# Graph layers 1 to 3: one loop of 830 (tile, node range) steps over a ring of 16 gathered tiles, in place of 782 tile steps and 48 boundary products

### What is the reference?

```python
dst = minimum((6250 * uniform(100000) ** 2.0).astype(int32), 49999)   # sorted; src follows
h = relu(layernorm(x)); x = x + attention(h, Wq, Wk, Wv, Wscale, src, dst)       # layer 0, plus h inside
h = relu(layernorm(x)); x = x + leaky(segment_sum(norm * (h[src] + (h[src] * h[dst]) @ W1.T + b1), dst))
h = relu(layernorm(x)); x = x + relu(segment_sum((h @ W2[rel])[src] * w * sigmoid(gate[src, rel]), dst))
h = relu(layernorm(x)); x = x + h + segment_sum((h @ W3[rel])[src], dst)
```

### What does the change do?

Passes 1 to 3 take 830 steps, one for each pair of a tile and a node range that it touches. Gathered rows go straight into a ring of 16 tiles, where the product reads them at an address loaded into a register; ScalarE's copy of each tile goes, except for the tiles that SyncE fetches. TensorE loads at each step the number of landed tiles that it needs, ScalarE at each tile the number of steps after which a slot is free. The boundary products, their one-hots and adds go, with the tables for them at the start. In layer 2 the update of X and the statistics come after the pass; in layer 3 the pass sums on top of X + h, and the output is stored from the sums when all adds are done. Node tables are laid out with a partition's rows together, and the source numbers are turned accordingly. In the last ten packs of layer 0, five one-hot packs move from ScalarE to GpSimd, and the weighing comes ahead of the adds. The diff, cut to its core:

```diff
-STEPS = EDGE_TILES + EXTRA
+STEPS = PASS_TILES + EXTRA
+HELD = 2 * RING
...
+LATE = range(PACKS - LAG + 1, PACKS, 2)
...
-        code_d = dram("code_d", (EDGE_TILES * P,), I32)
+        code_d = dram("code_d", (EDGE_TILES, 2 * P), I32)
...
+        held_at = idx0[0:1, :]
+        freed = col[0:1, 0, :].bitcast(I32)
+        hold = rows[:, 0:HELD * (F + 1)].rearrange("p (r f) -> p r f", f=F + 1)
...
-            link(v.tensor_copy(R[:, :, 0:2, :], RI[:, :, 0:2, :]))
-            link(v.scalar_tensor_tensor(R[:, :, 2, :], RI[:, :, 1, :], float(RELS), RI[:, :, 2, :],
+            link(v.tensor_copy(R[:, :, 0, :], RI[:, :, 0, :]))
+            link(v.tensor_scalar(RI[:, :, 0, :], RI[:, :, 1, :], 7, None, ALU.arith_shift_right))
+            link(v.tensor_scalar(R[:, :, 1, :], RI[:, :, 1, :], float(NODE_TILES), None, ALU.mult))
+            link(v.scalar_tensor_tensor(R[:, :, 1, :], RI[:, :, 0, :], 1.0 - float(P * NODE_TILES), R[:, :, 1, :],
+                                        ALU.mult, ALU.add))
+            link(v.scalar_tensor_tensor(R[:, :, 2, :], R[:, :, 1, :], float(RELS), RI[:, :, 2, :],
                                         ALU.mult, ALU.add), "rows")
-            link(v.scalar_tensor_tensor(RI[:, :, 2, :], RI[:, :, 1, :], float(RELS), RI[:, :, 2, :],
-                                        ALU.mult, ALU.add), "code")
+            link(v.tensor_copy(RI[:, :, 1:3, :], R[:, :, 1:3, :]), "code")
 
             link(v.tensor_copy(endsf, ends[:]))
...
-            v.wait_ge(s_scratch, 16 * 5)
-            link(v.tensor_copy(winb[:], winb_i[:]))
...
+            def step_tables():
+
+                link(v.tensor_tensor(needed[:], needed[:], win0[:], ALU.subtract))
+                link(v.tensor_scalar(needed[:], needed[:], float(PASS_TILES), None, ALU.min))
+                v.wait_ge(s_scratch, 16 * 4)
+                link(v.tensor_tensor(freed[:, 0:EDGE_TILES - 1], freed[:, 0:EDGE_TILES - 1], win[:, 1:EDGE_TILES], ALU.add))
...
+                alone = g > PACKS + 1
+                if alone and d < PACKS:
+                    weigh(d)
...
+                if 0 <= d < PACKS and not alone:
                     weigh(d)
...
-            def sum_pass(g, n, width, weighted, after=()):
-
-                v.wait_ge(s_zeroed, n + 1)
-                staged(v, PASS_TILES, RING, [(AHEAD, lambda s, k, r: build(s, k, g["summed"], g["onehot"], weighted)),
-                                             (0, add(width, g))], {0: windows})
-                v.wait_ge(g["added"], PASS_TILES)
-                add_extra(width, g, after)
+            def sum_pass(g, width, weighted):
+
+                staged(v, STEPS, RING, [(AHEAD, lambda s, k, r, *tile: build(s, k, g["summed"], g["onehot"], *tile)),
+                                        (0, add(width, g))], {0: windows, **({AHEAD: tiles_of} if weighted else {})})
+                v.wait_ge(g["added"], STEPS)
...
+            sum_pass(gr2, F, True)
+            p2_x(0, TILES)
+            for b in range(BATCHES):
+                if b + 1 < BATCHES:
+                    p2_x((b + 1) * TILES, min(TILES, NODE_TILES - (b + 1) * TILES))
+                p2_stats(b * TILES, min(TILES, NODE_TILES - b * TILES), b + 1)
...
-            def final(at, n, turn):
-                v.wait_ge(gr3["added"], turn + (PASS_TILES - 1))
-                to = X[:, bass.ds(at, n), :]
-                v.tensor_tensor(to, to, SUMS[:, bass.ds(at, n), 0:F], ALU.add).then_inc(s_final, 1)
...
-            def gather(q, table, width, freed, written):
+            def gather(q, table, width, written):
 
                 def body(s, k, r):
                     if k in ASSISTED:
                         return
-                    for free in freed:
-                        reuse(g, free, s, RING)
                     for d, n in written:
                         g.wait_ge(d, n)
                     g.wait_ge(q["idx"], gathers_before(k, r) + 1)
                     waited()
-                    g.indirect_dma_start(ring[:, k % RING, 0:width], None, table,
+                    g.indirect_dma_start(hold[:, (k + 1) % HELD, 0:width], None, table,
                                          bass.IndirectOffsetOnAxis(ap=idx[:, k % RING:k % RING + 1], axis=0)).then_inc(q["rows"][k % RING], 16)
                 staged(g, PASS_TILES, ROUND, [(0, body)])
...
+            for b in LATE:
+                for s in range(b * PACK, (b + 1) * PACK):
+                    g.wait_ge(att["summed"], s - RING + 1)
+                    waited()
+                    g.tensor_scalar(onehot[:, s % RING, :], iota_row[:], near[:, s:s + 1], None,
+                                    ALU.is_equal).then_inc(att["late"], 1)
...
+            def released(q, s):
+
+                if isinstance(s, int) and s < HELD:
+                    return
+                a.wait_ge(q["summed"], a.value_load(freed[0:1, bass.ds(s - HELD, 1)], min_val=1, max_val=STEPS))
+
             def index(q, kind):
 
                 def body(s, k, r):
                     if k in ASSISTED:
                         return
+                    released(q, s)
                     slot_free(a, q["rows"][k % RING], slot_uses(k, r))
                     a.activation(idx[:, k % RING:k % RING + 1], col[:, kind, bass.ds(s, 1)], ACT.Copy).then_inc(q["idx"], 1)
                 return body
 
-
-
-            keep_regs = [a.alloc_register(f"keep{k}") for k in range(RING)]
-
-            def keep_slots(s, n):
-                a.reg_load(keep_regs[0:n], keep_at[0:1, bass.ds(s, n)])
-                return [a.snap(r, min_val=0, max_val=NODE_TILES - 1) for r in keep_regs[0:n]]
-
-            def keep(q, where, width, done):
-
-                def body(s, k, r, at):
-                    rows_in = landed(a, q, k, r, width)
-                    at_least(a, done, s)
-                    a.activation(where[:, bass.ds(at, 1), 0:width], rows_in.rearrange("p (a f) -> p a f", a=1),
-                                 ACT.Copy).then_inc(done, 1)
+            def landed(q, width):
+
+                def body(s, k, r):
+                    if k not in ASSISTED:
+                        a.wait_ge(q["rows"][k % RING], 16 * (slot_uses(k, r) + 1))
+                        a.sem_inc(q["kept"], 1)
+                        return
+                    n = ASSISTED.index(k)
+                    released(q, s)
+                    a.wait_ge(s_helped[n], LANDED * (r + 1 + q["turn"] * len(range(n, ASSISTS, len(ASSISTED)))))
+                    a.activation(hold[:, (k + 1) % HELD, 0:width], helped[:, n, 0:width], ACT.Copy).then_inc(q["kept"], 1)
+                    a.wait_ge(q["kept"], s + 1)
...
-            def sum_pass(g, hot, width):
-                def gathered(s, k, r):
+            def sum_pass(g, width):
+                def gathered(s, k, r, at):
                     t.wait_ge(g["onehot"], s + 1)
-                    rows_in = landed(t, g, k, r, width)
+                    t.wait_ge(g["kept"], t.value_load(needed[0:1, bass.ds(s, 1)], min_val=1, max_val=PASS_TILES))
                     at_least(t, g["added"], s - RING + 1)
-                    t.matmul(ps[k % RING][:, 0:width], onehot[:, k % RING, :], rows_in, start=True, stop=True).then_inc(g["summed"], 1)
-
-                staged(t, PASS_TILES, ROUND, [(0, gathered)])
-                t.wait_ge(g["kept"], PASS_TILES)
-                t.wait_ge(s_extra_hot, hot)
-                extra_products(g, width, onehot_x, lambda i, j, at: keep_g[:, bass.ds(at[i], 1), 0:width].rearrange(
-                    "p a f -> p (a f)"), {0: kept})
+                    t.matmul(ps[k][:, 0:width], onehot[:, k, :], hold[:, bass.ds(at, 1), 0:width].rearrange("p a f -> p (a f)"),
+                             start=True, stop=True).then_inc(g["summed"], 1)
+
+                staged(t, STEPS, RING, [(0, gathered)], {0: held_in})
...
-                    sp.dma_start(table[bass.ds(s * P, P), :], staged_rows[:, k, :]).then_inc(d["stored"][k], 16)
+                    sp.dma_start(table[:, bass.ds(s, 1), :].rearrange("p a f -> p (a f)"), staged_rows[:, k, :]).then_inc(d["stored"][k], 16)
...
-            t1 = t1_d.rearrange("(t p) f -> p t f", p=P)
+            t1 = t1_d.rearrange("(p t) f -> p t f", p=P)
...
+            sp.wait_ge(gr3["added"], STEPS)
+            cuts = [NODE_TILES // 4 * k for k in range(4)] + [NODE_TILES - 1]
+            for a, b in zip(cuts, cuts[1:]):
+                sp.dma_start(tiles[:, a:b, :], SUMS[:, a:b, 0:F]).then_inc(s_out, 16)
+            sp.dma_start(out[full:N, :], SUMS[0:NTAIL, NODE_TILES - 1, 0:F]).then_inc(s_out, 16)
```

More of the change, by code:

```diff
@@ L63 @@
 AHEAD = 4
-VSLOTS = 4
 UNROLL = 32
@@ L164, in slot_uses, with made_late @@
     return r * len(same) + sum(j < k for j in same)
+def made_late(g):
+    return sum(h <= g for h in LATE)
 def slot_free(eng, sem, r):
@@ L206, in graph_layers @@
         span = sb("span", [P, MAIN * PACK * QVW])
-        col = sb("col", [P, 4, STEPS])
+        col = sb("col", [P, 4, EDGE_TILES])
```

(151 more changed lines are left out.)

65 lines of the change are left out of this document (9 added, 56 removed).

### What does the profiler show before the change?

How to read it: one execution, slowest core, us unless ns; L and a number is a source line. 1 busy time by engine, 2 the same in 40 slices (tenths; PEclk the granted TensorE clock), 3 DMA queues, 4 the chain that set the end, 5 groups by cost and what they waited for, 6 DMA issues and landing times.

```text
span 4492.5 us, 96156 instructions
## 1 busy us (share of the span) xinstructions
PE 2868.4 (64%) x9766; PEld 2024.6 (45%) x9766; DVE 2393.5 (53%) x7799; ACT 1698.1 (38%) x6590; POOL 3100.0 (69%) x3305
## 2 busy tenths in 40 slices
PE   5566676766646666666677666666668666666665
PEld 4456565655534444444444444444444344444444
DVE  6577777777644444444475444444446444444444
ACT  3244444444443333333374333333333333333332
POOL 3777777777457777777634777777772677777775
PEclk9687768777655555555587555555558655555555
DMA  4555555555232222222224222222224322222222
GB/s 142 135 137 136 137 135 136 137 136 136 53 75 55 55 55 55 55 55 55 47 113 146 55 55 55 55 55 55 55 54 175 98 55 55 55 55 55 55 55 69
DMA packets 209802, 376.56 MB, mean 84 GB/s; under 512 B 68123, under 2 KB 130333, under 8 KB 209262
## 3 DMA queue, kind: packets, MB, share of 16 engines
q0 software_dynamic: 114240, 265.85, 24.1%
q1 hardware_dynamic: 95022, 105.77, 7.9%
HBM read 304.28 MB, written 67.09 MB: 83 GB/s over the span
## 4 chain that ended last, share of the span: by engine, by line
PE 32%; DMA 24%; issue 21%; DVE 9%; POOL 8%; DVEq 3%; ACT 1%; POOLq 1%; ACTq 0%; SPq 0%
PE ps L1389 21%; DMA span<-t_d,idx 21%; POOL span L945 7%; PE ps L1415 2%; PE ps L1330 2%; DMA span<-qv_d,idx 2%; PE ps L1416 2%; PE ps L1288 2%; DVE onehot L552 2%; DVEq L445 1%; DVE SUMS L676 1%; POOL rows L945 1%; PE ps L1354 1%; POOL span L933 1%; DVE SUMS L725 1%
## 5 line engine op out<-in xcount | busy, mean ns | idle before, releaser
L933 POOL DMA_INDIRECT span<-t_d,idx x2304 | 2175.1, 944 | 848.9 <-PE ps L1389 449.5
L1389 PE MATMUL ps<-span,onehot 128*128 128x128 f32 (+1 forms) x4692 | 1788.5, 488 | 1125.1 <-issue 647.5
L1389 PEld LDWEIGHTS ps<-span,onehot 128*128 128x128 f32 x4692 | 1170.1, 311 | 1744.5 <-issue 1091.8
L1044 ACT ACTIVATE rows<-span 128x128 f32 (+1 forms) x2346 | 728.0, 310 | 1903.6 <-DMA span<-t_d,idx 1849.5
L725 DVE TENSOR_TENSOR SUMS<-SUMS,ps 128x128 f32 (+1 forms) x2346 | 678.8, 289 | 1269.9 <-PE ps L1389 1253.1
L552 DVE TENSOR_SCALAR onehot<-iota_row,col 128x128 f32<-128x128 f32 x2346 | 747.5, 319 | 366.7 <-PE ps L1389 354.7
L945 POOL DMA_INDIRECT span<-qv_d,idx x672 | 641.8, 955 | 209.9 <-issue 190.4
L1330 PE MATMUL ps<-work,onehot 128*128 128x133 f32 x1664 | 373.3, 372 | 197.1 <-DVE SUMS L676 173.8
L1053 ACT ACTIVATE onehot<-iota_row,near 128x128 f32<-128x128 f32 x832 | 303.0, 396 | 381.1 <-PE ps L1330 371.9
L1028 ACT ACTIVATE idx<-col 128x1 int32 (+1 forms) x2304 | 427.8, 187 | 3.0
L1330 PEld LDWEIGHTS ps<-work,onehot 128*128 128x128 f32 x1664 | 309.2, 261 | 243.2 <-DVE SUMS L676 204.5
(11 more groups left out here) (204 smaller groups left out, 1690.6 us busy)
## 6 DMA issues: line engine op xcount, KB each, us to landing
span<-t_d SPq DMA_DIRECT2D x3584, 0.5 KB
t_d<-rows SPq DMA_DIRECT2D x98, 512.0 KB, 2.6
span<-t_d,idx POOLq DMA_INDIRECT x2304
span<-t_d SPq DMA_DIRECT2D x1792, 0.5 KB
work<-near_d SPq DMA_DIRECT2D x208, 128.0 KB, 3.3
span<-qv_d,idx POOLq DMA_INDIRECT x672
qv_d<-rows SPq DMA_DIRECT2D x49, 132.0 KB, 1.7
rows<-qv_d,idx POOLq DMA_INDIRECT x160
```

The lines of the kernel that those rows point to most:

```text
L933: g.indirect_dma_start(ring[:, k % RING, 0:width], None, table, bass.IndirectOffsetOnAxis(ap=idx[:, k % RING:k % RING + 1], axis=0)).then_ ...
L1044: a.activation(where[:, bass.ds(at, 1), 0:width], rows_in.rearrange("p (a f) -> p a f", a=1), ACT.Copy).then_inc(done, 1)
L1389: t.matmul(ps[k % RING][:, 0:width], onehot[:, k % RING, :], rows_in, start=True, stop=True).then_inc(g["summed"], 1)
```

### What were the times without the change?

| what | before |
|---|---|
| time, median of 3 | 4500.95 us (4499.67 to 4503.18) |
| profiled execution: its own time / its span | 4494.36 us / 4492.5 us |
| busy: PE, DVE, ACT, POOL | 2868.4, 2393.5, 1698.1, 3100.0 us |
| granted TensorE clock, mean | 0.601; in the passes 0.50 |
| first gather of layer 0 / first gather of pass 1 | starts at 119.9 / 1271.7 us |
| last add of the 782 steps, pass 1 / 2 / 3 | starts at 2234.0 / 3371.9 / 4466.8 us |
| 48 boundary products, pass 1 | 12.89 us of PE |
| last store of the table of layer 1 | 6.91 us from issue to landing |

### What happened to the run time?

The edit cost 3.5% of the run time.

The changed kernel took 4657.18 us (median, 4654.96 to 4659.54) against 4500.4 us of the kernel before: 1.035 times, 95% interval 1.0338 to 1.0362. The profiled execution's span was 4653.1 us against 4492.5 us.

| stretch, us | before | changed | difference |
|---|---|---|---|
| start to the first gather of pass 1 | 1271.7 | 1263.1 | -8.6 |
| first gather to last add, passes 1, 2, 3 | 962.2, 961.9, 962.9 | 1032.8, 1031.8, 1031.2 | +208.8 |
| last add of pass 1 to first gather of pass 2 | 176.0 | 162.7 | -13.3 |
| last add of pass 2 to first gather of pass 3 | 131.9 | 116.7 | -15.2 |
| last add of pass 3 to the end | 25.7 | 14.8 | -10.9 |

A forecast was written before the change was run, and what follows sets the result against it. The prediction took GpSimd's gathers, about 1.25 us each, to bound the passes; terms of -13, -10, -8, -6, -6 and -4 us summed to about -47, giving 4453 us, range 4432 to 4480.

The forecast's parts named there:

- TensorE's step: In passes 1 to 3, TensorE's 830 steps must take 1.157 us each; estimated 0.8 to 1.0 us, under GpSimd's pace.
- The passes are bound by the gathers: In the three passes, 768 gathers at about 1.25 us each make some 960 us a pass, their number unchanged.
- a deeper ring gives nothing back: Inside a pass, a deeper ring and fewer waits on GpSimd were to give back next to nothing.
- A load of 12 words: On TensorE's step: a 12-word load took 0.847 us, so some 0.1 us was put down for a step's one word.
- the loop's own loads: In TensorE's pass loop: with these loads included, a step was estimated at 0.8 to 1.0 us.
- Two steps back to back: On TensorE in the kernel before: two such steps took 1.20 us, used to estimate the new step.
- The strongest way to the other side: TensorE's or VectorE's step reaches 1.25 us, a pass 1037 us, time near 4685 us; slower by over 0.2% had chance 0.10.
- The ends: Behind the last adds of passes 1, 2 and 3, savings of 13, 10 and 8 us.
- The start and layer 0: Before pass 1: -6 us for table work, -6 for overlapped weighing at layer 0's end, -4 for layer 1's table store.
- The sum of -47 us: Over the whole kernel: the forecast savings at the start, layer 0's end, layer 1's table store and behind the passes.

### Why was the prediction wrong?

The forecast was 4453 us, and the kernel took 4657 us. The main cause is one term, TensorE's step. The forecast put a step at 0.8 to 1.0 us, under the 1.157 us that 768 gathers of 1.25 us leave to each of 830 steps. It measured 1.24 us, so a pass took 1032 us instead of 962, three times 70 us. What filled it is TensorE's own instruction queue: register loads, range checks and the loop's jump, one after the other. The slow steps freed the slots of the ring late, and so the gathers started late. With only the one-word loads of a step gathered into one load per eight steps, and their range checks left out, the same kernel took 4457.5 us, 0.9891 times the kernel before on the same chip (0.9875 to 0.9908). ScalarE's one-word loads gathered in the same way left it at 4659 us.

Point by point:

- The passes are bound by the gathers, at 1.25 us each, and a deeper ring gives nothing back. Right for the kernel before: the gathers started every 1.249 us through all three passes, and a further register load on each of TensorE's steps there, 0.30 us, left the time at 1.0005 times (0.9995 to 1.0014). It held again where TensorE's loads were gathered: the gathers again started every 1.25 us.
- A load of 12 words took 0.847 us, so some 0.1 us were put down for the one word of a step. This is the step that failed. One word took 0.303 us, and the load comes with a range check and gaps: 0.65 us of the queue from its start to the wait behind it. A load has a large fixed part (0.303 us for one word, 0.602 us for eight, 0.847 us for twelve), which dividing a long load by its words hides.
- With the loop's own loads a step was put at 0.8 to 1.0 us. The second half of the same miss: 1.06 us from step to step, and 1.36 us more at each turn of the eight-step loop for the jump, the load of eight slot numbers and their register work. Unrolling the loop to 112 steps alone brought 4558 us.
- Two steps back to back were read from the end of a pass of the kernel before, 1.20 us for both. The reading is right, and the second product ended only 0.43 us after the first (at 2232.05 and 2231.62 us). But that is the pace of the array, and no register load stood in the queue between the two. With the loads gathered, steps of the new loop that waited for nothing lay 0.47 us apart.
- The strongest way to the other side was named as register loads and waits in sequence that bring TensorE's or VectorE's step to 1.25 us, a pass to 1037 us and the time to 4685 us. That is what happened, at 1.24 us and 1032 us, and a slower kernel was given a chance of 0.10. The engine is TensorE: with VectorE's loop left as it was and TensorE's loads alone gathered, the loss was gone. The waits on TensorE's queue count only as instructions of it: in the records none of them lasted.
- The ends: -13, -10 and -8 us behind the passes were forecast, -13.3, -15.2 and -10.9 came. In the second, 3 of the 5 us more are an operation of VectorE that no longer stands behind a fill of the sums by GpSimd (below). The start and layer 0 were to give 16 us and gave 8.6: the first gather of layer 0 came 3.5 us earlier, its gathers took 3 us longer, and the stretch from its last gather to pass 1 got 7.9 us shorter. The sum of -47 us stands beside a measured -48; that it comes so close is luck in part, as the misses of its terms cancel.

Why a short load is dear on this engine can be read in its queue. 0.03 us after the first weight load of a product had started (1705.437 us) the queue was at the next step's register operation (1705.466), before the product's second half began (1705.602); after the start of a one-word load it took 0.36 us to the next instruction (1705.659 and 1706.021). The Trainium skill (Perfetto Trace Analysis, Per-engine timelines) says that the sequencer is free for the next instruction once it has pushed an engine instruction to the wait queue, but that an instruction of the sequencer's own has to execute first. The trace agrees by those two numbers. So the queue's own work adds up from step to step, though TensorE's matmuls were busy for only 64 of 100 us. Of the 0.65 us, 0.36 are the load and 0.29 the check behind it.

### What carries over to other kernels?

When a change puts register loads, range checks or register waits into a loop, add up the queue's step by itself, from one load of the same number of words and one turn of the same loop, and compare it with the pace of the engine that bounds the loop; busy time won't show it. Load many words at once and use them from registers over several steps: here one load of eight words (0.59 us) in place of eight loads of one with their checks (0.65 us of queue each, in one round of the loop) turned 1.035 times the time before (1.0338 to 1.0362) into 0.9891 times (0.9875 to 0.9908). A cost that one loop hides in its slack can be all of the loss in another that has more steps at the same pace.

### What did the runs show of the hardware that was not expected?

A register load's time is not in proportion to its words on TensorE's queue: 0.303 us for one, 0.602 us for eight, 0.847 us for twelve. On ScalarE's queue one word took 0.278 us.

A fill by GpSimd held one kind of VectorE operation and not another. Timeline of the kernel before, at the end of layer 2, where GpSimd clears the sums:

```profile
3398.79 5.53 POOL L952 MEMSET SUMS<- 128x6517 f32 x1 [30.13 <-DVE X L849]
```

```profile
3400.84 0.21 DVE L530 TENSOR_TENSOR ln<-ln 128x49 f32<-128x49 f32 x1
3401.09 3.28 DVE L531 TENSOR_SCALAR ln<-ln 128x49 f32<-128x49 f32 x1
```

The changed kernel, which doesn't clear the sums there:

```profile
3508.93 0.19 DVE L506 TENSOR_SCALAR ln<-ln 128x49 f32<-128x49 f32 x1
```

The operation with one tensor took 3.28 us and ended at 3404.37, with the fill (3398.79 + 5.53 = 3404.32); alone it took 0.19 us. The operation with two tensors ahead of it ran beside the fill in 0.21 us. At the end of layer 0, where GpSimd clears the sums in both kernels, the operation with one tensor took 4.29 us before and 4.63 us as changed and ended within 0.05 us of the fill each time. The Trainium skill (SBUF — State Buffer, SBUF: two separate sides) says that VectorE and GpSimd share a pair of ports, which goes whole to the instruction that starts first; a VectorE operation in a two-port mode contends for it with any GpSimd instruction, one with two inputs only with a GpSimd instruction that reads. With 3.28 and 0.21 us the trace agrees on both kinds, if the first ran in such a mode, which no run here shows.
